# Softmax division of a windowed-attention layer: eleven of sixteen octets divided in channel rows, with the sums inverted in columns and spread by DMA

## The chip, the cores and the metric

One core of one Trainium2 chip runs the whole layer. The metric is the device time in microseconds (us), the median of the runs shown; one further execution was recorded by the hardware profiler, and every duration below comes from that one.

## What is computed

A transformer layer on shifted windows: 8 images of 16x128 tokens with 32 channels, cut into 128 windows of 4x32 = 128 tokens, 4 heads of 8 channels. All is fp32. Cut to what matters:

```
y    = layernorm(x) rolled by (-2,-2), cut into windows of 128 tokens
q,k,v= y @ qkv_w + qkv_b          (4 heads of 8 channels)
attn = softmax(q k^T * scale + rel_pos_bias + shift_mask)
o    = (attn @ v) @ proj_w + proj_b, rolled back
x    = x + o
out  = x + gelu(layernorm(x) @ fc1_w + fc1_b) @ fc2_w + fc2_b
```

## The kernel before, in words

The program of every engine is written out by hand as a loop over 64 **pairs** of windows (`PAIRS`), p = 0 to 63; 8 pairs (`PPI`) are an image, and 4 pairs an **octet** of eight windows (16 octets, q = 0 to 15). Below, s is the pair's place in its image, p mod 8. Each engine runs its own list in order, and semaphores join the lists; nothing else sets the order.

In pair p TensorE does, in this order: what belongs to the octet or the next image (below); on even p the transpose of 16 row maxima (`transpose_max`, L906); the weighted values of pair p-2 (L992); the bias and the scores of pair p in `ps2` (L957, L972, "second scores"); the bias and scores of pair p+5 in `ps1` (L919, L943, "first scores"). VectorE takes the row maximum of the first scores (`row_max`, L560), and `bias_s1` of the next pair waits for it, since nearly all first scores use the one buffer `ps1`. On odd p GpSimd splits a pair of maxima (`middle_max`, L433), TensorE transposes it in the next pair, ScalarE copies it to `m_rows` (L760) and SyncE sends it by DMA into `q_rows` (L289), where the second scores of pairs p+2 and p+3 read it. ScalarE exponentiates the second scores (L765), and `bias_s2` of pair p+1 waits for that, since `ps2` is one buffer too.

The weighted values of an octet gather in `pav`, in **channel rows**: partition 32h + 16i + d holds channel d of head h (d = 8 the sum of the probabilities) for window i of each pair, and the 512 columns are 4 pairs of 128 tokens. The octet q is then finished so: at p = 4q+5 ScalarE copies `pav` to `oT` (L831); at 4q+6 TensorE transposes it to tokens (`tokens_first`, four 128x128, L1094) and VectorE divides (`normalize`: reciprocal L567, product L569); at 4q+7 TensorE transposes the quotient back (`channels_first`, two 128x128, L1100) and ScalarE copies it (L822); at 4q+8 TensorE projects it (`project_out`, L1121; for the last two octets L1107) and VectorE adds it to x (`add_attention`, L579).

Around this go two layer norms for each image. The first (of image b+3) has its sums on VectorE at s = 0, mean and centring on GpSimd at s = 1, the square on ScalarE at s = 3, the sum of squares on VectorE and variance, **power** (-1/2, `power`, L403) and scaling on GpSimd at s = 5. The second (of image m, once its attention is added) has these steps at s = 4, 4, 5, 7, 7 of the following image, and its scaling, the mlp bias (L443) and its transpose on VectorE (`channels_second`, L595) at s = 0, 1 and 6 of the one after. GpSimd also makes the lowest part of q and k (`low_part`, L421) at s = 2 and 4 and adds the projection bias (L438) at s = 2; VectorE makes the remainder of q and k (`remainder`, L551) at s = 1 and 3. SyncE issues nearly all DMAs, 21 for an image, in one list. After pair 63 come the two matmuls of the mlp with gelu between them.

## Time and profile before

| | before |
|---|---|
| median of 3 runs | 213.64 us (212.81 to 215.82) |
| profiled execution | 213.55 us, of which the recorded span is 211.7 us |
| TensorE busy | 190.5 us (90% of the span), granted clock 0.992 of full speed |
| VectorE, ScalarE, GpSimd busy | 157.1, 146.6, 134.1 us (74, 69, 63%) |
| DMA | 25.61 MB |
| chain that ended last | TensorE 53%, GpSimd 13%, issue 13%, ScalarE 7%, SyncE's queue 5% |

The pair loop takes about 155 of the 212 us (its first exponential starts at 31.5 us, its last at 185.8 us). A busy share says how full an engine is, not that it bounds the time: for that, look at what an instruction waited for. The time from the start of one exponential to the next is the length of a pair.

### The profile page before, as it was taken

To read this page: it belongs to the slowest core of one execution; us is meant where nothing else is said; L and a number is where in the kernel's file an instruction comes from. 1 tells how busy PE (TensorE), PEld (TensorE's weight loads), DVE (VectorE), ACT (ScalarE), POOL (GpSimd) and SP (SyncE) were. 2 spreads that over 40 slices of the span, in tenths; PEclk is the share of its full clock that TensorE was granted. 3 is DMA by queue.
4 is the path that set the end of the run, shared out by engine and by line. 5 is a ranking of instruction groups with operands and counts; after the bars stand their busy time and mean duration, and the time that the engine had idled before them with its cause. 6 is when DMAs were issued, how large, how long until landed. Compare 5 with 4: busy or idle time off the path is not lost.

```text
span 211.7 us, 10978 instructions
## 1 busy us (share of the span) xinstructions
PE 190.5 (90%) x4768; PEld 115.9 (55%) x4768; DVE 157.1 (74%) x221; ACT 146.6 (69%) x217; POOL 134.1 (63%) x148
## 2 busy tenths in 40 slices
PE   0789869798989999999999999999999998979884
PEld 0754534456556657656665676576567654443212
DVE  3895956675768878876987888687766977657874
ACT  7555378645868588768867895877557656588883
POOL 7786399671246995999499869844762291702730
PEclk9999979999999999999999999999999999999999
DMA  6924538656433741554365236414620000000324
GB/s 187 273 65 143 172 125 246 165 174 191 137 119 105 217 141 60 176 155 132 107 182 161 81 112 177 127 62 152 207 58 5 8 5 6 3 0 3 150 99 152
DMA packets 24296, 25.61 MB, mean 121 GB/s; under 512 B 3556, under 2 KB 21732, under 8 KB 24164
## 3 DMA queue, kind: packets, MB, share of 16 engines
q1 hardware_dynamic: 23496, 24.16, 37.3%
q10 hardware_dynamic: 752, 0.74, 1.3%
q8 instruction: 38, 0.62, 1.2%
q14 instruction: 10, 0.08, 0.1%
HBM read 16.24 MB, written 8.39 MB: 116 GB/s over the span
## 4 chain that ended last, share of the span: by engine, by line
PE 53%; POOL 13%; issue 13%; ACT 7%; SPq 5%; DVE 4%; DMA 3%; POOLq 0%; DVEq 0%; ACTq 0%
PE pav L992 10%; PE ps L957 9%; PE ps L972 7%; POOL rstd L403 4%; SPq L213 4%; PE ps L943 4%; PE ps L919 4%; PE ps L1010 3%; POOL parts L421 3%; PE pq L1094 3%; PE pq L880 2%; PE pq L1100 2%; ACT prob L765 2%; DMA X<-x_tok 2%; ACT q_rows L770 2%
## 5 line engine op out<-in xcount | busy, mean ns | idle before, releaser
L560 DVE TENSOR_REDUCE m_parts<-ps 128x8 f32<-128x1024 f32 x64 | 78.1, 1222 | 31.7 <-PE ps L943 31.4
L765 ACT ACTIVATE prob<-ps 128x1024 f32<-128x1024 f32 x64 | 65.5, 1024 | 34.9 <-PE ps L972 33.6
L403 POOL TENSOR_TENSOR rstd<-var,neghalf 128x16 f32<-128x16 f32 x16 | 47.4, 2963 | 8.2 <-DVE var L525 7.3
L992 PE MATMUL pav<-prob,va 128*32 128x128 f32 x1024 | 42.2, 278 | 0.2 <-issue 0.2
L957 PE MATMUL ps<-rel_j,id_b 96*32 96x512 bf16 x512 | 40.2, 380 | 2.2 <-DVE m_parts L560 0.9
L972 PEld LDWEIGHTS ps<-q_rows,k_rows 64*64 64x64 bf16 x1024 | 16.9, 106 | 27.0 <-issue 22.4
L992 PEld LDWEIGHTS pav<-prob,va 128*32 128x32 f32 x1024 | 24.8, 109 | 9.5 <-ACT prob L765 4.6
L972 PE MATMUL ps<-q_rows,k_rows 64*64 64x128 bf16 x1024 | 27.6, 224 | 1.8 <-DMA q_rows<-m_rows 1.6
L943 PEld LDWEIGHTS ps<-k_rows,q_rows 64*64 64x64 bf16 x1024 | 22.7, 108 | 6.5 <-issue 0.6
L943 PE MATMUL ps<-k_rows,q_rows 64*64 64x128 bf16 x1024 | 25.6, 217 | 0.0
L919 PE MATMUL ps<-rel_i,ident_b 64*64 64x512 bf16 x256 | 25.3, 383 | 0.0
L433 POOL TENSOR_TENSOR m_parts<-m_parts 128x16 bf16<-128x16 f32 x32 | 7.0, 218 | 23.6 <-DVE m_parts L560 23.5
L421 POOL TENSOR_TENSOR parts<-rest,parts 128x512 bf16<-128x512 f32 x15 | 17.3, 1159 | 3.2 <-ACT parts L748 3.2
L957 PEld LDWEIGHTS ps<-rel_j,id_b 96*32 96x32 bf16 x512 | 13.4, 97 | 5.7 <-ACT prob L765 4.1
L413 POOL TENSOR_TENSOR yn<-xc,rstd 128x512 f32<-128x512 f32 x13 | 13.9, 1070 | 1.0
L395 POOL TENSOR_TENSOR xc<-X,mean 128x512 f32<-128x512 f32 x12 | 12.6, 1047 | 1.7 <-DVE yn L540 0.8
L383 POOL TENSOR_SCALAR mean<-ssum 128x16 f32<-128x16 f32 x11 | 2.8, 257 | 16.8 <-DVE ssum L507 16.2
L760 ACT ACTIVATE m_rows<-pq 32x128 bf16<-32x128 f32 x32 | 8.2, 255 | 7.3 <-PE pq L906 7.0
L507 DVE TENSOR_REDUCE ssum<-X 128x16 f32<-128x512 f32 x16 | 10.9, 683 | 2.9 <-DMA X<-x_tok 2.6
L551 DVE SCALAR_TENSOR_TENSOR rest<-pq,qk_bias,parts 128x512 f32<-128x512 f32 x14 | 10.4, 746 | 3.2 <-ACT parts L742 3.2
L519 DVE TENSOR_REDUCE vsum<-sq 128x16 f32<-128x512 f32 x16 | 10.8, 676 | 0.9 <-ACT sq L731 0.7
L742 ACT ACTIVATE parts<-pq,qk_bias 128x512 bf16<-128x512 f32 x14 | 9.6, 684 | 2.6 <-PE pq L880 2.3
(128 smaller groups left out, 309.4 us busy)
## 6 DMA issues: line engine op xcount, KB each, us to landing
slots<-parts SPq DMA_DIRECT2D x21, 256.0 KB, 3.0
q_rows<-slots SPq DMA_DIRECT2D x42, 128.0 KB
k_rows<-slots SPq DMA_DIRECT2D x40, 128.0 KB
X<-x_tok SPq DMA_DIRECT2D x8, 256.0 KB, 4.0
y_tok<-res SPq DMA_DIRECT2D x7, 256.0 KB, 2.0
q_rows<-m_rows SPq DMA_DIRECT2D x32, 8.0 KB
bias_parts<-rel_parts SPq DMA_DIRECT2D x3, 128.0 KB
slots<-parts SPq DMA_DIRECT2D x3, 128.0 KB, 3.5
```

The lines of the kernel that those rows point to most:

```text
L395: pool.tensor_tensor(per_window(xc[:, i, :]), per_window(img(n)), mean[:, i, :].unsqueeze(2).to_broadcast([128, WPI, C]), ALU.subtract).th ...
L403: pool.tensor_tensor(rstd[:, i, :], var[:, i, :], neghalf[:], ALU.pow).then_inc(rstd_done[i], 1)
L413: pool.tensor_tensor(per_window(yn[:, i, :]), per_window(xc[:, i, :]), rstd[:, i, :].unsqueeze(2).to_broadcast([128, WPI, C]), ALU.mult).t ...
L421: pool.tensor_tensor(parts[:, n % 2, LOW, u, :], rest[:, u, :], parts[:, n % 2, MID, u, :], ALU.subtract).then_inc(lo_done, 1)
L507: dve.tensor_reduce(ssum[:, i, :], per_window(img(n)), AX.X, ALU.add).then_inc(sum_done[i], 1)
L560: dve.tensor_reduce(dst, first_home(j)[:].rearrange("p (a u n) -> p a u n", u=2, n=TOK), AX.X, ALU.max, negate=True).then_inc(max_done, 1)
L765: act.activation(prob[:, j % NPROB, :], ps2[:], ACT.Exp).then_inc(exp_done, 1)
L919: pe.matmul(home[64 * c:64 * (c + 1), 512 * e:512 * (e + 1)], ident_b[64 * e:64 * (e + 1), 64 * e:64 * (e + 1)], rel_i[64 * e:64 * (e + 1) ...
L943: mm = pe.matmul(home[64 * c:64 * (c + 1), 512 * e + at:512 * e + at + TOK], q_rows[64 * e:64 * e + 64, b % NBUF, half], k_rows[64 * e:64 ...
L957: pe.matmul(ps2[32 * c:32 * (c + 1), 512 * e:512 * (e + 1)], id3_b[0:96, :], rel_j[0:96, c, e].unsqueeze(2).to_broadcast([96, 2, 2, TOK]), ...
L972: mm = pe.matmul(ps2[64 * c:64 * (c + 1), 512 * e + at:512 * e + at + TOK], k_rows[64 * e:64 * e + 64, b % NBUF, half], q_rows[64 * e:64 * ...
L992: mm = pe.matmul(pav[32 * h:32 * (h + 1), 128 * (j % 4):128 * (j % 4 + 1)], va[:, b % 2, at:at + 32], prob[:, j % NPROB, src:src + 128], s ...
```

## The change

The first eleven octets (`BY_ROWS` = 11, q = 0 to 10) are divided where they lie, in channel rows. After the exponential of p = 4q+5 ScalarE issues a DMA that takes the 8 rows of sums from `oT` (8 x 512) into 128 partitions x 32 (`sums_col`). VectorE inverts them at 4q+7 (`invert_sums`). SyncE writes the reciprocals to DRAM at 4q+7 (`write_recs`) and at 4q+8 reads them back so that each row fills the 16 partitions of its head and window (`spread_recs`, 128 x 512). VectorE multiplies at 4q+11 (`scale_values`, 128x512, both inputs in SBUF), and at 4q+12 TensorE projects from the product with sixteen 32-column matmuls (`project_rows`, K = 128, 64 moving columns) and VectorE adds to x. So tokens_first, channels_first, both normalize instructions and ScalarE's second copy are gone for them, and x is complete four pairs later. Octets 11 to 15 keep the old way, always with the two full matmuls of L1107 (before: octets 14 and 15 only).

For images 0 to 4 the second norm starts at p = 8(m+2) instead of 8(m+1)+4: sums, mean and centring at s = 0, the square at s = 1, sum of squares, variance and power at s = 3, scaling at s = 4, transpose and mlp bias at s = 7. Image 5 keeps its start at p = 52, but its transpose comes at p = 59 and its mlp bias at p = 57.

```
+BY_ROWS = 11
@@ swin_kernel @@
+        def second_begin(m):
+            return PPI * (m + 2) if 2 * m + 1 < BY_ROWS else PPI * (m + 1) + 4
+        def second_due(p, steps):
+            return [m for m in range(B - 2) if p - second_begin(m) == steps]
+        def octet_at(p, steps, rows):
+            q, r = divmod(p - steps, 4)
+            return r == 0 and (0 <= q < BY_ROWS if rows else BY_ROWS <= q < OCTETS)
@@ sync @@
+            def write_recs(q):
+                sp.wait_ge(rcol_done, q + 1)
+                after(sp, d_wide[q % 2], 16 * (q // 2))
+                sp.dma_start(sum_scratch[q % 2], rec_col[:, q % 2, :]).then_inc(d_recs[q % 2], 16)
+            def spread_recs(q):
+                sp.wait_ge(d_recs[q % 2], 16 * (q // 2 + 1))
+                after(sp, scaled_done, q - 1)
+                sp.dma_start(rec_wide[:, q % 2, :],
+                             sum_scratch[q % 2].unsqueeze(1).to_broadcast([8, 16, 512])).then_inc(d_wide[q % 2], 16)
...
+                if octet_at(p, 7, True):
+                    write_recs((p - 7) // 4)
+                if octet_at(p, 8, True):
+                    spread_recs((p - 8) // 4)
@@ gpsimd @@
-                if s == 0 and 0 <= b - 2 < B - 2:
-                    scale(second_norm(b - 2))
-                if s == 1 and 0 <= b - 2 < B - 2:
-                    add_mlp_bias(b - 2)
...
-                if s == 4 and 0 <= b - 1 < B - 2:
-                    mean_of(second_norm(b - 1))
-                    center(second_norm(b - 1), b - 1)
+                for m in second_due(p, 3):
+                    variance_of(second_norm(m))
+                    power(second_norm(m))
                 if s == 4 and n < B:
                     low_part(n, 1)
+                for m in second_due(p, 4):
+                    scale(second_norm(m))
+                for m in second_due(p, 0):
+                    mean_of(second_norm(m))
+                    center(second_norm(m), m)
...
+                for m in second_due(p, 7 if p < PAIRS - PPI else 5):
+                    add_mlp_bias(m)
@@ vector @@
+            def invert_sums(q):
+                dve.wait_ge(d_sums[q % 2], 16 * (q // 2 + 1))
+                after(dve, d_recs[q % 2], 16 * (q // 2))
+                dve.reciprocal(rec_col[:, q % 2, :], sums_col[:, q % 2, :]).then_inc(rcol_done, 1)
+            def scale_values(q):
+                dve.wait_ge(d_wide[q % 2], 16 * (q // 2 + 1))
+                after(dve, proj_done, q)
+                dve.tensor_tensor(scaled[:], oT[:, q % 2, :], rec_wide[:, q % 2, :], ALU.mult).then_inc(scaled_done, 1)
...
-                if p % 4 == 0 and 0 <= (p - 8) // 4 < OCTETS:
+                if octet_at(p, 12, True):
+                    add_attention((p - 12) // 4)
+                if octet_at(p, 8, False):
                     add_attention((p - 8) // 4)
+                if octet_at(p, 7, True):
+                    invert_sums((p - 7) // 4)
+                if octet_at(p, 11, True):
+                    scale_values((p - 11) // 4)
...
-                if p % 4 == 2 and 0 <= (p - 6) // 4 < OCTETS:
+                if octet_at(p, 6, False):
                     normalize((p - 6) // 4)
@@ scalar @@
+                if octet_at(p, 5, True):
+                    q = (p - 5) // 4
+                    act.wait_ge(oT_done, q + 1)
+                    after(act, rcol_done, q - 1)
+                    act.dma_start(sums_col[:, q % 2, :], oT[HD:128:16, q % 2, :]).then_inc(d_sums[q % 2], 16)
...
-                if s == 5 and 0 <= b - 1 < B - 2:
-                    square(second_norm(b - 1))
+                for m in second_due(p, 1):
+                    square(second_norm(m))
@@ tensor @@
-            def project_out(q):
...
+            def project_rows(q):
+                pe.wait_ge(scaled_done, q + 1)
...
+                for j in range(4):
+                    for c in range(4):
+                        at = 128 * j + 32 * c
+                        mm = pe.matmul(Q0[32 * c:32 * (c + 1), 64 * j:64 * (j + 1)], scaled[:, at:at + 32], P("wpr"),
+                                       start=True, stop=True)
+                mm.then_inc(proj_done, 1)
...
+                if octet_at(p, 12, True):
+                    project_rows((p - 12) // 4)
```

How this moves instructions is seen in each engine's list. VectorE, from the row maximum of s = 2 to the one of s = 3. Before (pairs 26 and 27; the row maximum is L560, and the reciprocal and product ahead of it belong to s = 2):

```order
L567 RECIPROCAL rec<-pq 128x32 [waits on_done,otok_done]
L569 TENSOR_TENSOR onorm<-pq,rec 128x256 [waits rec_done]
L560 TENSOR_REDUCE m_parts<-ps 128x2x2x2 [waits s1_done]
L551 SCALAR_TENSOR_TENSOR rest<-pq,qk_bias,parts 128x512 [waits hi_done,lo_done]
L560 TENSOR_REDUCE m_parts<-ps 128x2x2x2 [waits mT_done,s1_done]
L579 TENSOR_TENSOR X<-X,pq 128x2x4x32 [waits xpb_done,proj_done]
```


The same place in the change (the row maximum is L592; `rec_col` is invert_sums, `scaled` is scale_values, `rest` the remainder, `vsum` the second norm's sum of squares):

```order
L592 TENSOR_REDUCE m_parts<-ps 128x2x2x2 [waits s1_done]
L598 RECIPROCAL rec_col<-sums_col 128x32 [waits d_recs1,d_sums1]
L603 TENSOR_TENSOR scaled<-oT,rec_wide 128x512 [waits proj_done,d_wide0]
L583 SCALAR_TENSOR_TENSOR rest<-pq,qk_bias,parts 128x512 [waits hi_done,lo_done]
L551 TENSOR_REDUCE vsum<-sq 128x16 [waits rstd_done1,sq_done1]
L592 TENSOR_REDUCE m_parts<-ps 128x2x2x2 [waits mT_done,s1_done]
```


Between the two row maxima one instruction has become four, and the two of s = 2 are gone.

GpSimd, from the maxima of one odd pair to the next ones. Before, from s = 5 (image b+3's first norm: `var`, `rstd`, `yn`) over the split of maxima of s = 7 (`m_parts`, L433) to that of s = 1:

```order
L389 TENSOR_SCALAR var<-vsum 128x16 [waits rstd_done0,vsum_done0]
L403 TENSOR_TENSOR rstd<-var,neghalf 128x16 [waits yn_done0,var_done0]
L413 TENSOR_TENSOR yn<-xc,rstd 128x512 [waits yTp_done0,xc_done0,rstd_done0]
L433 TENSOR_TENSOR m_parts<-m_parts 128x2x8 [waits mT_done,max_done]
L389 TENSOR_SCALAR var<-vsum 128x16 [waits rstd_done1,vsum_done1]
L403 TENSOR_TENSOR rstd<-var,neghalf 128x16 [waits yn_done1,var_done1]
L413 TENSOR_TENSOR yn<-xc,rstd 128x512 [waits yT2_done,xc_done1,rstd_done1]
L433 TENSOR_TENSOR m_parts<-m_parts 128x2x8 [waits mT_done,max_done]
```


In the change, from the split of maxima of s = 3 (L464) over s = 5 to s = 7; the rows marked yn_done1 are the second norm's, `parts` is low_part:

```order
L464 TENSOR_TENSOR m_parts<-m_parts 128x2x8 [waits mT_done,max_done]
L420 TENSOR_SCALAR var<-vsum 128x16 [waits rstd_done1,vsum_done1]
L434 TENSOR_TENSOR rstd<-var,neghalf 128x16 [waits yn_done1,var_done1]
L452 TENSOR_TENSOR parts<-rest,parts 128x512 [waits d_scr_lo,mid_done]
L444 TENSOR_TENSOR yn<-xc,rstd 128x512 [waits yT2_done,xc_done1,rstd_done1]
L464 TENSOR_TENSOR m_parts<-m_parts 128x2x8 [waits mT_done,max_done]
L420 TENSOR_SCALAR var<-vsum 128x16 [waits rstd_done0,vsum_done0]
L434 TENSOR_TENSOR rstd<-var,neghalf 128x16 [waits yn_done0,var_done0]
L444 TENSOR_TENSOR yn<-xc,rstd 128x512 [waits yTp_done0,xc_done0,rstd_done0]
L464 TENSOR_TENSOR m_parts<-m_parts 128x2x8 [waits mT_done,max_done]
```


The second norm's power now stands between the splits of s = 3 and s = 5 with low_part and the scaling behind it; before it stood between those of s = 7 and s = 1 with only the scaling behind it.

## Rows read from the trace of the kernel before

**Rows 1.** Page: busy us (share of the span) and instructions of each engine

```profile
PE 190.5 (90%) x4768; PEld 115.9 (55%) x4768; DVE 157.1 (74%) x221; ACT 146.6 (69%) x217; POOL 134.1 (63%) x148
```

**Rows 2.** Timeline, 96.7 to 102 us, ScalarE and TensorE (start us, us, engine, line, form, [idle before])

```profile
96.76 1.02 ACT L765 ACTIVATE prob<-ps 128x1024 f32<-128x1024 f32 x1 [0.20 <-PE ps L972]
...
97.08 0.66 PE L1094 MATMUL pq<-par,oT 128*128 128x128 f32 x4
...
97.67 0.66 PE L992 MATMUL pav<-prob,va 128*32 128x128 f32 x16
...
99.16 1.02 ACT L765 ACTIVATE prob<-ps 128x1024 f32<-128x1024 f32 x1
...
99.48 0.44 PE L1100 MATMUL pq<-par,onorm 128*128 128x128 f32 x2
...
101.32 1.02 ACT L765 ACTIVATE prob<-ps 128x1024 f32<-128x1024 f32 x1 [0.86 <-PE ps L972]
...
101.63 0.46 PE L1121 MATMUL pq<-par,onT 64*64 64x64 f32 x16
```

**Rows 3.** Timeline near the end of the pair loop, ScalarE, exponentials of two plain pairs

```profile
176.75 1.02 ACT L765 ACTIVATE prob<-ps 128x1024 f32<-128x1024 f32 x1 [0.86 <-PE ps L972]
...
178.84 1.02 ACT L765 ACTIVATE prob<-ps 128x1024 f32<-128x1024 f32 x1 [0.92 <-PE ps L972]
```

**Rows 4.** Timeline, 74 to 152.1 us, first and last of 33 exponentials (pairs 16 and 48)

```profile
74.27 1.02 ACT L765 ACTIVATE prob<-ps 128x1024 f32<-128x1024 f32 x1
...
152.06 1.02 ACT L765 ACTIVATE prob<-ps 128x1024 f32<-128x1024 f32 x1 [1.35 <-PE ps L972]
```

**Rows 5.** Timeline, 106.5 to 109.1 us, VectorE: a pair with three extra instructions

```profile
106.53 1.23 DVE L560 TENSOR_REDUCE m_parts<-ps 128x8 f32<-128x1024 f32 x1 [0.75 <-PE ps L943]
107.67 0.35 DVE L567 RECIPROCAL rec<-pq 128x32 f32<-128x32 f32 x1
...
109.02 1.19 DVE L560 TENSOR_REDUCE m_parts<-ps 128x8 f32<-128x1024 f32 x1
```

**Rows 6.** Costliest groups on the page (line engine op, shapes xcount | busy, mean ns | idle)

```profile
L551 DVE SCALAR_TENSOR_TENSOR rest<-pq,qk_bias,parts 128x512 f32<-128x512 f32 x14 | 10.4, 746 | 3.2 <-ACT parts L742 3.2
...
L519 DVE TENSOR_REDUCE vsum<-sq 128x16 f32<-128x512 f32 x16 | 10.8, 676 | 0.9 <-ACT sq L731 0.7
```

**Rows 7.** Timeline, VectorE and GpSimd: a squared sum, the power and what follows

```profile
105.47 1.16 POOL L421 TENSOR_TENSOR parts<-rest,parts 128x512 bf16<-128x512 f32 x1
...
148.95 0.67 DVE L519 TENSOR_REDUCE vsum<-sq 128x16 f32<-128x512 f32 x1
...
150.00 2.93 POOL L403 TENSOR_TENSOR rstd<-var,neghalf 128x16 f32<-128x16 f32 x1
...
153.01 1.05 POOL L413 TENSOR_TENSOR yn<-xc,rstd 128x512 f32<-128x512 f32 x1
...
154.02 0.22 POOL L433 TENSOR_TENSOR m_parts<-m_parts 128x16 bf16<-128x16 f32 x1
```

**Rows 8.** Timeline, 145.7 to 148 us: from a maximum's transpose to the next row maximum

```profile
145.79 0.09 PEld L906 LDWEIGHTS pq<-ident_b,m_parts 128*32 128x32 bf16 x1 [0.35 <-POOL m_parts L433]
...
147.81 1.22 DVE L560 TENSOR_REDUCE m_parts<-ps 128x8 f32<-128x1024 f32 x1
```

**Rows 9.** Timeline, 48 us: TensorE behind a maximum that GpSimd's power held up

```profile
48.16 0.09 PEld L906 LDWEIGHTS pq<-ident_b,m_parts 128*32 128x32 bf16 x1 [1.32 <-POOL m_parts L433]
```

**Rows 10.** Timeline, 183.6 to 185.6 us: GpSimd and a VectorE instruction with two SBUF inputs

```profile
183.69 1.29 POOL L443 TENSOR_TENSOR X<-X,par 128x512 f32<-128x512 f32 x1
183.83 1.71 DVE L540 TENSOR_TENSOR yn<-xc,rstd 128x512 f32<-128x512 f32 x1 [0.89 <-POOL rstd L403]
```

**Rows 11.** Timeline: DMA issues on ScalarE's queue, and a wait for the row of maxima

```profile
31.99 1.19 ACTq L213 DMA_DIRECT2D k_rows<-slots  x2
...
154.06 2.11 SPq L289 DMA_DIRECT2D q_rows<-m_rows  x2
...
156.26 0.26 PEld L972 LDWEIGHTS ps<-q_rows,k_rows 64*64 64x64 bf16 x16 [0.60 <-DMA q_rows<-m_rows]
```

112 lines of the change are left out of this document (58 added, 54 removed).

## The prediction

> **What bounds the kernel now.** I read the engine totals first (TensorE 90% busy [rows 1]), then the chain of waits, then the timeline pair by pair, because a busy share does not say what ends a pair. A pair that carries nothing extra takes 2.09 us from one exponential to the next [rows 3]: exponential (1.02), bias into `ps2`, second scores, exponential. No saving on TensorE gets below this loop. A pair with tokens_first (0.59 from its start to the weighted values behind it) takes 2.40, the one with channels_first (0.44 with its tail) takes 2.16 [rows 2]. So TensorE sets most pairs, but only narrowly: of about 1.0 us of transposes in an octet, 0.31 + 0.07 = 0.38 is above the loop.
>
> Two other lists are nearly as tight. VectorE's row maximum starts its next instruction 1.14 us after its own start, and the first scores of the next pair wait for it. With three extras the spacing is 2.49 us, and the row maximum then starts with no idle time [rows 5]: more than about 0.9 us of extras in one pair makes VectorE the bound of that pair. GpSimd's power takes 2.93 us, and the next split of maxima stands behind it; at 48 us TensorE waited 1.32 us for such a split [rows 9]. From pair 16 to pair 48 four images take 77.79 us, 19.45 each [rows 4].
>
> **What is removed.** Eleven times the transposes: 11 x 0.38 = 4.2 us at most off the path, half at s = 2 and 3, half at s = 6 and 7. ScalarE's second copy lies beside other work: nothing.
>
> **The new projection.** 32 passes of 64 columns in four column groups: as many columns as the weighted values' 16 passes of 128. L992 lasts 0.66 with its tail, L1121 0.46 [rows 2]. I take 0.47, against L1121's 0.4: +0.07, bounds 0 and +0.2. It sits in s = 0 and 4.
>
> **VectorE, s = 3.** In front of one row maximum there now stand invert_sums, scale_values, the remainder and the second norm's squared sums. Prices: reciprocal at most 0.35 [rows 5], product as the remainder 0.70 to 0.75, remainder 0.75, squared sums 0.68 [rows 6], each 0.06 less when they follow closely. From the row maximum of s = 2 to the end of the squared sums: 1.14 + 0.35 + 0.70 + 0.75 + 0.68 less overlaps = 3.45 us, where a pair took 2.16.
>
> **GpSimd behind it.** Variance and power wait for those squared sums. Before, from their end (149.62) to the end of the split (154.24) it was 4.62 us with only the scaling in between; now low_part stands there too, 1.16 long and 1.11 with the overlap [rows 7]. So the split of s = 5 ends 5.73 us after the squared sums. TensorE asks for it at the start of s = 6, two pairs of about 2.2 us later: 4.1 us. It stalls some 1.6 us, in each image. Queued behind it in TensorE's list are weighted values, second scores and the next first scores, so everything waits. This is the mechanism of [rows 9]. The same power at s = 7 and 1 before had two free pairs behind it.
>
> **One image, summed.** Squared sums' start of the chain 3.45; power and split 5.73; from the split to the row maximum of s = 6 2.02 and 0.05 for the semaphore, 2.07 [rows 8]; then four pairs to the next row maximum of s = 2. In these: at s = 7 reciprocal, product and transpose; at s = 0 the sum into x and now both norms' sums (0.41 + 2 x 0.68), spacing 2.8; then 1.3 until the first scores may start, 0.7 for them, and the bare 2.1. The power of the first norm starts behind the late split and holds GpSimd until 4.4 us after it, when the yn that s = 0 transposes is ready. With TensorE alone this gives 10.3.
>
> VectorE's product has two inputs in SBUF, and a row shows what that means: a like instruction began 0.14 us after GpSimd's L443, lasted 1.71 where the remainder of the same size lasts 0.75 [rows 6], and ended 0.56 after it [rows 10]. scale_values is due at s = 7 about 3.5 us after the split, amid power and scaling, and would wait up to 0.9: 10.6. I take 10.4. The Trainium skill (SBUF — State Buffer, "two separate sides") says that a VectorE instruction with two SBUF inputs and a GpSimd one lock each other out for the whole instruction; this trace agrees, and the rule speaks against the change, since the old quotient read PSUM; with the lock in every image (10.6) the total below would be 0.8 higher, without it (10.3) 0.4 lower.
>
> Sum 3.45 + 5.73 + 2.07 + 10.4 = 21.65 against 19.45: +2.2 us. The 19.45 holds small hesitations of TensorE, part of which fall into the new waits; I take +2.0 (a choice), bounds +1.3 and +2.6. It applies to images with a second norm at s = 3, a remainder and a low_part: pairs 16 to 47, four times. **+8.0.**
>
> **Pairs 48 to 63.** Octets 10 and 11 are both projected at p = 52: 0.47 and 0.60 (four passes as tokens_first) against 0.4, +0.7 in a pair at the loop's bound. The split needed at p = 54 now has image 4's power and scaling and image 5's mean and centring before it: +0.6. At p = 58 image 4's mlp bias (1.29, the L443 of [rows 10]) stands between image 5's power and the split: +0.8. The wider projections at 56 and 60 add 0.4, and 48 and 50 save 0.4. **+2.1.** The mlp behind them is unchanged.
>
> **Pairs 0 to 15.** Pair 14 loses 0.4 and pair 8 some 0.3, image 0's norm leaves GpSimd; but SyncE's list is behind here, and one more issue ahead of a row of maxima costs its 0.6. **0**, bounds -1 and +1.
>
> **DMA, hidden.** Issues cost 0.6 each [rows 11]. ScalarE's starts while the exponential runs, as at 31.99 (0.45 into it), and ends with it. SyncE gets 4 more in an image, 2.4 us, in a list that once kept TensorE waiting 0.60 for its row [rows 11]; behind spread_recs at s = 4 stand the scatters and gathers, behind write_recs at s = 7 the last gathers and the row of maxima. The longer image gives it that time back: nothing, or up to 0.6 an image where the stall at s = 6 does not come. The sums have from the exponential of s = 1 to 1.14 after the row maximum of s = 2, over 3 us, and the row of maxima needed 2.2 from issue to its use (154.06 to 156.26 [rows 11]). The wide rows have over two pairs more. Cover gone, each late us is a us, for VectorE's row maximum stands behind the wait.
>
> **Total.** 213.55 (its own time, 0.09 under the median) + 8.0 + 2.1 + 0 = 223.7 us.
>
> **Rivals.**
> - *The saving comes through* (chance 0.20). If neither VectorE's heap nor GpSimd's split ends a pair last, 11 x 0.38 = 4.2 is gained and about 1.5 lost at p = 52 to 60: 210.9. For it: both engines are idle 26 and 37% of the span [rows 1]. Against: the idle time is in other pairs, and both lists are in order. It decides if the split of s = 5 is there within 4.1 us of the squared sums. Were the whole 1.0 us of an octet on the path, it would be 202.6; the loop of 2.09 forbids that. This rival holds the faster side (0.08) and 0.12 just below no change.
> - *Only VectorE's heap* (0.12). The split is in time, because low_part or the power is shorter or starts earlier: s = 3 costs 1.2, s = 7 and 0 some 0.3, s = 2 and 6 give back 0.6, the remainder being a TensorE that waits less elsewhere: about +0.6 an image, 213.6 + 2.4 + 2.1 = 218, or down to 214.
> - *The sums come late* (0.08). The first DMA writes 128 pieces of 128 bytes while gathers fly. Took it 4 us, s = 3 would grow by 0.8 and everything behind it: 227.
> - *The forecast* (0.60): 218.5 to 227.
>
> **Numbers.** Over 2% (4.3 us) is about what a measurement of this kernel can tell from no change. Faster 0.08; within 2% 0.19 (0.12 of the first rival, 0.07 of the second and the forecast's lower edge); slower 0.73. The range from 214 to 229 leaves out the first rival's 0.20. The forecast's own range is 218.5 to 227.
>
> **What would show it.** In the changed profile: (1) TensorE's L962 waiting for GpSimd's m_parts L464 by over 1 us once in each of four images; (2) the row maximum of s = 3 some 3.4 us behind that of s = 2, with no idle time; (3) images of 21 to 22 us between pairs 16 and 48; (4) two or more scale_values longer than 1 us beside GpSimd; (5) pair 52 at 2.9; (6) few waits of VectorE for the two DMAs. Wrong would be: bare pairs of 2.1 at s = 6, a DMA named as what the reciprocal or the product waits for, or pairs 48 to 63 no longer than before.

## The result, and the profile after

| | before | changed | ratio, with its 95% interval |
|---|---|---|---|
| median of 4 runs each | 214.56 us (212.81 to 215.82) | 230.61 us (229.87 to 231.03) | 1.0751 [1.0705, 1.0797] |
| forecast | | 223.7 us (214 to 229) | 1.047 |

Some executions of a kernel are over 1.5% longer than its fastest, most of them at a lower granted clock; the ratios leave them out, the medians do not, and the recorded executions of e3, e9, e16 and e18 below are of that kind.

The change is slower, as forecast, but by 16.05 us where 10.1 were forecast. The profiled execution of the changed kernel took 231.03 us (span 229.2, granted clock 0.978). Its engine totals and its slices, where before had [rows 1]:

```profile
PE 190.8 (83%) x4842; PEld 112.6 (49%) x4842; DVE 160.5 (70%) x221; ACT 143.9 (63%) x206; POOL 137.8 (60%) x148
PEclk9999979999799988999999999999999999999999
DMA packets 28872, 28.88 MB, mean 126 GB/s; under 512 B 6724, under 2 KB 24900, under 8 KB 28740
```

TensorE is busy as long as before (190.5 us) in a span 17.5 us longer, so the difference is waiting. The transposes and projections did get shorter, 16.4 us of busy time where they had 25.0, but other groups last longer, in part at the lower clock shown in the last section. A pair is numbered by the exponential that ends it. The length of the stretches, from exponential to exponential, tells where:

| pairs | before | changed | difference | forecast |
|---|---|---|---|---|
| 0 to 16 | 42.73 | 45.21 | +2.5 | 0 |
| 16 to 24, 24 to 32 | 19.38, 19.80 | 23.77, 22.47 | +4.4, +2.7 | +2.0 each |
| 32 to 40, 40 to 48 | 19.45, 19.16 | 21.16, 21.68 | +1.7, +2.5 | +2.0 each |
| 48 to 63 | 33.76 | 37.46 | +3.7 | +2.1 |
| after 63 | 25.88 | 25.82 | 0 | 0 |

The two ends of the four images (before: [rows 4]), in the changed kernel's timeline of ScalarE:

```profile
76.84 1.02 ACT L812 ACTIVATE prob<-ps 128x1024 f32<-128x1024 f32 x1 [1.18 <-PE ps L1028]
...
165.92 1.02 ACT L812 ACTIVATE prob<-ps 128x1024 f32<-128x1024 f32 x1 [0.94 <-PE ps L1028]
```

89.08 us for four images, 22.27 each (before 19.45; forecast 21.45).

**The forecast chain is there.** VectorE and GpSimd of the changed kernel at pairs 34 to 38, start, length, engine, line, and in brackets the idle time ahead and what ended it:

```profile
128.28 1.23 DVE L592 TENSOR_REDUCE m_parts<-ps 128x8 f32<-128x1024 f32 x1 [0.87 <-PE ps L999]
129.42 0.34 DVE L598 RECIPROCAL rec_col<-sums_col 128x32 f32<-128x32 f32 x1
129.68 0.63 DVE L603 TENSOR_TENSOR scaled<-oT,rec_wide 128x512 f32<-128x512 f32 x1
130.23 0.74 DVE L583 SCALAR_TENSOR_TENSOR rest<-pq,qk_bias,parts 128x512 f32<-128x512 f32 x1
130.89 0.67 DVE L551 TENSOR_REDUCE vsum<-sq 128x16 f32<-128x512 f32 x1
131.48 1.21 DVE L592 TENSOR_REDUCE m_parts<-ps 128x8 f32<-128x1024 f32 x1
```

```profile
131.93 2.93 POOL L434 TENSOR_TENSOR rstd<-var,neghalf 128x16 f32<-128x16 f32 x1
134.83 1.16 POOL L452 TENSOR_TENSOR parts<-rest,parts 128x512 bf16<-128x512 f32 x1
135.95 1.05 POOL L444 TENSOR_TENSOR yn<-xc,rstd 128x512 f32<-128x512 f32 x1
136.96 0.22 POOL L464 TENSOR_TENSOR m_parts<-m_parts 128x16 bf16<-128x16 f32 x1
```

```profile
137.23 0.09 PEld L962 LDWEIGHTS pq<-ident_b,m_parts 128*32 128x32 bf16 x1 [1.69 <-POOL m_parts L464]
```

The heap on VectorE from row maximum to end of the squared sums is 3.28 us (3.45 forecast), from there to the end of the split 5.62 (5.73), and TensorE waits 1.69 (1.6). The same wait is 1.55, 1.69, 1.69 and 1.21 us in the four images. Pairs 32 to 40, which show nothing else, take 21.16 us. Pairs 40 to 48 take 21.68 with the shortest of the four waits, a row 0.42 late, and 1.40 us in which TensorE stood idle with nothing released (last section); pairs 24 to 32 hold 2.03 us of such idle time.

**What the forecast did not have.** TensorE's weight loads of the second scores, waiting for the row of maxima that SyncE sends, and SyncE's list ahead of one of these:

```profile
60.22 0.26 PEld L1028 LDWEIGHTS ps<-q_rows,k_rows 64*64 64x64 bf16 x16 [2.06 <-DMA q_rows<-m_rows]
...
76.37 0.26 PEld L1028 LDWEIGHTS ps<-q_rows,k_rows 64*64 64x64 bf16 x16 [1.35 <-DMA q_rows<-m_rows]
...
83.44 0.26 PEld L1028 LDWEIGHTS ps<-q_rows,k_rows 64*64 64x64 bf16 x16 [2.74 <-DMA q_rows<-m_rows]
```

```profile
68.05 3.00 SPq L219 DMA_DIRECT2D q_rows<-slots  x3
71.16 3.03 SPq L219 DMA_DIRECT2D k_rows<-slots  x3
...
79.24 0.54 SPq L311 DMA_DIRECT2D value_sums<-rec_col  x1
79.87 0.54 SPq L219 DMA_DIRECT2D q_rows<-slots  x1
80.50 0.69 SPq L219 DMA_DIRECT2D k_rows<-slots  x1
81.24 0.57 SPq L305 DMA_DIRECT2D q_rows<-m_rows  x1
81.90 0.62 SPq L316 DMA_DIRECT2D rec_wide<-value_sums  x1
```

That row was ready at 75.67 us (ScalarE's copy), went out at 81.24 and was there at 83.44. The same six gathers before the change:

```profile
65.49 2.44 SPq L213 DMA_DIRECT2D q_rows<-slots  x3
68.03 1.83 SPq L213 DMA_DIRECT2D k_rows<-slots  x3
```

All waits for such rows sum to 8.9 us from 28 us on; before it was 3.6. Five of the changed kernel's six such waits come before 84 us, ahead of the first wait for the split at s = 6 (93.60). SyncE also waits in its list for the reciprocals, 6.6 us in five waits ahead of the write, and no row is late right behind these. VectorE waits for the sums besides:

```profile
120.16 0.35 DVE L598 RECIPROCAL rec_col<-sums_col 128x32 f32<-128x32 f32 x1 [0.83 <-DMA sums_col<-oT]
```

### The profile page after: what moved, and what is told of

It is laid out like the page before. It is cut to its first block, busy times and chain, and to the rows that moved or that the text cites. A ratio compares the mean times of both kernels' runs of the same rounds, so it can differ in the third digit from the quotient of the medians.

```text
span 229.2 us, 11158 instructions
## 1 busy us (share of the span) xinstructions
PE 190.8 (83%) x4842; PEld 112.6 (49%) x4842; DVE 160.5 (70%) x221; ACT 143.9 (63%) x206; POOL 137.8 (60%) x148
## 3 DMA queue, kind: packets, MB, share of 16 engines
HBM read 19.16 MB, written 8.57 MB: 121 GB/s over the span
## 4 chain that ended last, share of the span: by engine, by line
issue 39%; POOL 31%; PE 16%; ACT 5%; DMA 4%; DVE 2%; SPq 1%; POOLq 1%; DVEq 0%; ACTq 0%
POOL rstd L434 9%; POOL m_parts L464 4%; POOL xc L426 4%; POOL X L469 4%; POOL yn L444 3%; PE ps L1066 3%; DMA slots<-parts 3%; POOL parts L452 2%; POOL X L474 2%; PE ps L1105 2%; PE pav L1048 2%; DMA X<-x_tok 2%; ACT q_rows L817 1%; PE ps L1013 1%; POOL mean L414 1%
## 5 line engine op out<-in xcount | busy, mean ns | idle before, releaser
L592 DVE TENSOR_REDUCE m_parts<-ps 128x8 f32<-128x1024 f32 x64 | 77.9, 1219 | 44.0 <-PE ps L999 43.9
L1013 PE MATMUL ps<-rel_j,id_b 96*32 96x512 bf16 x512 | 40.9, 389 | 4.7 <-ACT prob L812 2.6
L1048 PEld LDWEIGHTS pav<-prob,va 128*32 128x32 f32 x1024 | 25.4, 110 | 9.0 <-ACT prob L812 3.4
L464 POOL TENSOR_TENSOR m_parts<-m_parts 128x16 bf16<-128x16 f32 x32 | 10.7, 335 | 29.2 <-DVE m_parts L592 29.2
L975 PE MATMUL ps<-rel_i,ident_b 64*64 64x512 bf16 x256 | 25.8, 391 | 0.2 <-DVE m_parts L592 0.2
L1013 PEld LDWEIGHTS ps<-rel_j,id_b 96*32 96x32 bf16 x512 | 12.4, 97 | 12.1 <-ACT prob L812 10.8
L962 PE MATMUL pq<-ident_b,m_parts 128*32 128x128 bf16 x32 | 7.2, 224 | 9.3 <-POOL m_parts L464 9.2
L444 POOL TENSOR_TENSOR yn<-xc,rstd 128x512 f32<-128x512 f32 x13 | 13.9, 1071 | 0.6
L539 DVE TENSOR_REDUCE ssum<-X 128x16 f32<-128x512 f32 x16 | 10.6, 677 | 2.8 <-DMA X<-x_tok 2.6
```

The lines of the kernel that those rows point to most:

```text
L444: pool.tensor_tensor(per_window(yn[:, i, :]), per_window(xc[:, i, :]), rstd[:, i, :].unsqueeze(2).to_broadcast([128, WPI, C]), ALU.mult).t ...
L464: pool.tensor_tensor(max_part(k, 1), full_max(k), max_part(k, 0), ALU.subtract).then_inc(mmid_done, 1)
L592: dve.tensor_reduce(dst, first_home(j)[:].rearrange("p (a u n) -> p a u n", u=2, n=TOK), AX.X, ALU.max, negate=True).then_inc(max_done, 1)
L975: pe.matmul(home[64 * c:64 * (c + 1), 512 * e:512 * (e + 1)], ident_b[64 * e:64 * (e + 1), 64 * e:64 * (e + 1)], rel_i[64 * e:64 * (e + 1) ...
L1013: pe.matmul(ps2[32 * c:32 * (c + 1), 512 * e:512 * (e + 1)], id3_b[0:96, :], rel_j[0:96, c, e].unsqueeze(2).to_broadcast([96, 2, 2, TOK]), ...
L1048: mm = pe.matmul(pav[32 * h:32 * (h + 1), 128 * (j % 4):128 * (j % 4 + 1)], va[:, b % 2, at:at + 32], prob[:, j % NPROB, src:src + 128], s ...
```

## The experiments

Each run below is compared with runs of the kernel before on the same chip, so ratios are to be compared, not microseconds of different tables. "Rows" are TensorE's waits for rows of maxima, "split" those for GpSimd's split, "wide" VectorE's waits for sums or wide reciprocals, each from 28 us to the last exponential and summed over the waits over 0.3 us (wide: 0.1).

| run | median us | ratio [95%] | rows | split | wide |
|---|---|---|---|---|---|
| changed | 230.61 | 1.0751 [1.0705, 1.0797] | 8.9 | 11.1 | 1.2 |
| e1_norm_alone | 220.16 | 1.0306 [1.0240, 1.0373] | 5.9 | 9.7 | |
| e2_sums_first | 230.0 | 1.0799 [1.0732, 1.0866] | 9.9 | 4.4 | 4.0 |
| e3_short_power | 229.72 | 1.0667 [1.0578, 1.0756] | 8.5 | 5.0 | 8.2 |
| e4_act_dma | 235.26 | 1.0999 [1.0909, 1.1090] | 3.9 | 7.4 | 8.8 |
| e8_norm_one_image_later | 229.18 | 1.0713 [1.0635, 1.0791] | 5.5 | 7.3 | 7.2 |
| e9_late_invert | 242.86 | 1.1270 [1.1185, 1.1356] | 11.9 | 4.9 | 15.4 |
| e5n_narrow_spread | 225.44 | 1.0503 [1.0407, 1.0598] | 8.7 | 7.0 | 0 |
| e10_no_dmas | 222.31 | 1.0408 [1.0334, 1.0483] | 4.6 | 4.7 | 0 |
| e12_no_dmas_no_heap | 220.98 | 1.0286 [1.0200, 1.0373] | 3.3 | 5.9 | 0 |
| e13_product_behind_max | 229.73 | 1.0732 [1.0606, 1.0859] | 13.9 | 5.9 | 1.5 |
| e15_transfers_on_before | 221.7 | 1.0304 [1.0225, 1.0382] | 13.4 | 4.4 | |
| e16_changed_no_dmas | 225.27 | 1.0465 [1.0368, 1.0561] | | | |
| e17_no_dmas_one_pair_earlier | 220.11 | 1.0172 [1.0022, 1.0322] | 2.6 | 6.3 | 0 |
| e18_narrow_on_before | 227.34 | | 16.2 | 3.2 | |
| e19_sums_only_on_before | 215.69 | 1.0057 [1.0013, 1.0100] | 4.2 | 3.1 | |
| e20_product_one_pair_earlier | 238.91 | 1.1152 [1.1039, 1.1264] | 7.7 | 4.6 | 19.8 |

The kernel before has 3.6, 4.1 and 0 us of these.

### Is it GpSimd and VectorE? Four runs that relieve one list each

**e1_norm_alone**: the kernel before with nothing but the second norm at its new places.

```
-                if s == 7 and 0 <= b - 1 < B - 2:
-                    square_sums(second_norm(b - 1))
+                for m in second_due(p, 3):
+                    square_sums(second_norm(m))
```

(and the other steps of the norm likewise.)

> The kernel before, with nothing of the division changed, but with the second norm of images 0 to 5 at the places of the change (sums at s=0, squared sums and power at s=3, scaling at s=4). Theory GpSimd (the power in front of the split of maxima of s=5 is the main cost): the split comes 5.7 us after the squared sums, TensorE asks for it after about 5 us (tokens_first stands in front), so it stalls about 0.8 us in each of four images and some in pairs 54 and 58: 217 to 219 us. Theory VectorE (only the heap with the two new instructions costs): the four stalls are absent, 213 to 215 us. Theory DMA (the new transfers cost): 214 us too.

Ratio 1.0306, above what each theory gave: moving one norm costs 6.5 us, without any new work. The wait for the split stands at s = 6 in each image, 1.04 to 1.23 us:

```profile
110.66 0.09 PEld L913 LDWEIGHTS pq<-ident_b,m_parts 128*32 128x32 bf16 x1 [1.04 <-POOL m_parts L439]
```

**e2_sums_first**: in the changed kernel the squared sums of images 0 to 3 go ahead of everything else of s = 3, so that GpSimd may start its power earlier by the reciprocal, the product and the remainder, 1.5 us.

```
+                for m in second_due(p, 3) if p < PAIRS - 2 * PPI else ():
+                    square_sums(second_norm(m))
                 if octet_at(p, 12, True):
                     add_attention((p - 12) // 4)
```

> The changed kernel with one move on VectorE: for images 0 to 3 the second norm's squared sums stand first in the list of s=3 instead of behind reciprocal, product and remainder. VectorE's work up to the row maximum is the same. Theory GpSimd: the power starts 1.7 us earlier, the stall at s=6 (1.4 to 1.7 us, four times) is gone, about 6 us less: 224 to 225 us. Theory VectorE: the heap of 3.4 us in front of the row maximum is as high as before, 229 to 231 us. Theory DMA: 230 us.

The wait at s = 6 is gone (pairs of 2.09), and no time is gained: VectorE now reaches its reciprocal early and waits for the sums (1.40, 0.74, 0.51, 0.97 us), pairs s = 4 take 2.9 to 3.7 us, and two rows of maxima come 2.43 and 2.28 late.

**e3_short_power**: the power of these images replaced by a product (the second norm of images 0 to 3 is therefore not computed).

```
-neghalf[:], ALU.pow).then_inc(rstd_done[i], 1)
+neghalf[:], ALU.mult if i == 1 and 1 <= seq <= 4 else ALU.pow).then_inc(rstd_done[i], 1)
```

> The changed kernel with the second norm's power of images 0 to 3 replaced by a product of the same shape (so the variance is not turned into 1/sqrt in these images; nothing else is left out). It takes 2.7 us of GpSimd's time away right there. Theory GpSimd: stall at s=6 gone, and the first norm's power and the port conflict at s=7 come earlier too: 6 to 8 us less, 222 to 225 us. Theory VectorE or DMA: 229 to 231 us.

The same: the power of 2.93 us is gone from four images, the waits for the split fall from 11.1 to 5.0 us, and the time falls by 0.8%, which the intervals do not tell from none. The waits for transfers on VectorE rise from 1.2 to 8.2 us.

**e4_act_dma**: the write and the spread are issued by ScalarE, behind the exponentials of 4q+7 and 4q+9, instead of SyncE.

```
-                if octet_at(p, 7, True):
-                    write_recs((p - 7) // 4)
-                if octet_at(p, 8, True):
-                    spread_recs((p - 8) // 4)
```

> The changed kernel with the write to DRAM and the spread issued by ScalarE (after the exponentials of pairs 4q+7 and 4q+9) instead of SyncE. Bytes and sizes are the same. Theory SyncE's list (two more issues in front of the rows of maxima): TensorE's waits for these rows (6.2 us in all, and the two stretches of half clock behind them) go back to the 1.6 us of before: 4 to 6 us less, 225 to 227 us. If it is the transferred bytes that make the rows late, or nothing of the DMA matters: 229 to 231 us.

The late rows of maxima go from 8.9 to 3.9 us, so SyncE's list was what delayed them. But the spread leaves one pair later, the product waits for it (1.74, 1.89 and so on, 8.6 us in all, and 0.2 for the sums), and the kernel is 2.5% slower still.

What follows from the four: the sum of the prediction had the right chain, and there is a second one, as long, hidden behind it. It runs through the transfers.

### The other half of the change, and the transfers

**e8_norm_one_image_later**: the changed kernel, with the second norm of images 0 to 3 at the old places of the image, eight pairs later.

```
         def second_begin(m):
+            if m < 4:
+                return PPI * (m + 2) + 4
```

(with square sums and power at s = 7, scaling, mlp bias and transpose at s = 0, 1, 6 of the next image.)

> The changed kernel, with the second norm of images 0 to 3 put exactly eight pairs later than in the kernel before: all its steps lie at the places of the image where they lay before (sums s = 4, square s = 5, sum of squares and power s = 7, scaling s = 0, mlp bias s = 1, transpose s = 6). The division in rows is untouched. This is the other half of the run that moved the norm alone (+6.4 us). If the two halves of the change add up, 230.6 - 6.4 = 224.2 us (223 to 226), no split of maxima is waited for over 1 us at s = 6, and what is left over 213.7 (about +10) is the price of the division itself. If the late sums take the place of the late split whatever GpSimd does, as in the three runs that relieved one list: 228 to 231. If all of the excess were GpSimd's: 214 to 218.

Ratio 1.0713: the halves cost 3.1% and 7.1% alone and 7.5% together. Both runs have the later norm of images 4 and 5, however, which lies in pairs 48 to 63 and costs 2.2 us (1.0%) there in e1. Without this double count the halves come to about 9.2%, still more than the 7.5%: they hide each other in part. "All of it is GpSimd's" falls, and so does "they add up". The waits moved to VectorE. Here the sums left while SyncE's transfers were flying (ScalarE's and SyncE's issues, then VectorE):

```profile
113.11 0.60 ACTq L904 DMA_DIRECT2D sums_col<-oT  x1
```

```profile
109.20 0.61 SPq L318 DMA_DIRECT2D rec_wide<-value_sums  x1
109.91 0.40 SPq L296 DMA_DIRECT2D slots<-parts  x1
110.40 1.86 SPq L219 DMA_DIRECT2D q_rows<-slots  x3
112.36 1.83 SPq L219 DMA_DIRECT2D k_rows<-slots  x3
```

```profile
119.10 0.35 DVE L608 RECIPROCAL rec_col<-sums_col 128x32 f32<-128x32 f32 x1 [2.30 <-DMA sums_col<-oT]
```

```profile
DMA  6799999999899988998559699999689875444389
```

16 KB took 5.99 us from issue to use. The last line is the busy share, in tenths, of the 16 DMA engines in 40 slices of 113 to 119 us: they are full. Over the octets where VectorE waited, the sums took 4.2 to 6.0 us.

**e10_no_dmas**: e8 without the three transfers; reciprocal and product read constants.

```
-                    act.dma_start(sums_col[:, q % 2, :], oT[HD:128:16, q % 2, :]).then_inc(d_sums[q % 2], 16)
...
-                if octet_at(p, 7, True):
-                    write_recs((p - 7) // 4)
-                if octet_at(p, 8, True):
-                    spread_recs((p - 8) // 4)
```

> The kernel e8_norm_one_image_later without the three transfers of the division: the reciprocal reads and the product multiplies by constants that were stored once at the start (the division itself is left out). All work of VectorE, TensorE, ScalarE and GpSimd stays. If the transfers (waits for the sums, SyncE's list, traffic) are what the division costs, this loses nearly all of the +10 us left in e8: 213 to 216. If VectorE's heap and the projection's place are what it costs, it stays within 2 us of e8: 222 to 225. My sum counted the transfers at 0 and the heap and projection at about +1 to +3 without the norm's places.

229.18 to 222.31 us: the transfers are 6.9 us of e8's 15.3, less than the first theory there asked for, far more than the second.

**e16_changed_no_dmas**: the same edit on the changed kernel itself.

> The changed kernel as it is, without the three transfers of the division: reciprocal and product use constants stored once at the start (the division itself is left out). All places of the second norm stay as changed. This is the kernel that the sum of the prediction describes, since the sum put the transfers at 0: by that sum 223.7 us (images of 21 to 22 us). If the transfers cost the changed kernel what they cost its relative with the norm at the old places (6.9 us): 223 to 225, and then the whole miss of the prediction is the transfers. If GpSimd's and VectorE's part was mis-sized too: 226 or more, or under 221.

Ratio 1.0465 [1.0368, 1.0561]; the prediction's 223.7 over its 213.55 is 1.0475. Without the transfers the changed kernel takes what the sum said. With them it is 1.0751, so they cost 2.9%, some 6.1 us (1.8% to 3.9% by the two intervals). (The one recorded execution of e16 had a granted clock of 0.66 throughout, so it gives no stretches.)

**e15_transfers_on_before**: the transfers alone, added to the kernel before, moving constants that nobody reads.

```
+                if p % 4 == 3 and 0 <= (p - 7) // 4 < 11:
+                    write_recs((p - 7) // 4)
+                if p % 4 == 0 and 0 <= (p - 8) // 4 < 11:
+                    spread_recs((p - 8) // 4)
...
+                    act.dma_start(sums_col[:, q % 2, :], o_const[HD:128:16, :]).then_inc(d_sums[q % 2], 16)
```

> The kernel before with the three transfers of the division added at the changed kernel's places and sizes (11 octets; constants are moved and nothing reads them), so that no engine of the computation waits for them. It shows what the issues in ScalarE's and SyncE's lists and the traffic cost by themselves. If a transfer costs only where VectorE waits for it (7.2 us of such waits in e8_norm_one_image_later, none in the kernel before): 213 to 215. If longer lists and traffic delay rows of maxima and TensorE: 217 to 221. My sum said 0.

+3.0%, 6.5 us, with no engine waiting for them. The lines of the second scores on its page and the place in the timeline:

```profile
L1006 PE MATMUL ps<-q_rows,k_rows 64*64 64x128 bf16 x1024 | 27.4, 223 | 9.2 <-DMA q_rows<-m_rows 8.6
```

```profile
118.55 0.53 SPq L303 DMA_DIRECT2D value_sums<-rec_col  x1
119.18 0.54 SPq L219 DMA_DIRECT2D q_rows<-slots  x1
119.81 0.55 SPq L219 DMA_DIRECT2D k_rows<-slots  x1
120.41 0.57 SPq L295 DMA_DIRECT2D q_rows<-m_rows  x1
...
123.22 0.29 PEld L1006 LDWEIGHTS ps<-q_rows,k_rows 64*64 64x64 bf16 x12 [2.46 <-DMA q_rows<-m_rows]
```

The row copied at 115.99 us went out 4.4 us later. The same row of the kernel before:

```profile
113.09 0.27 ACT L760 ACTIVATE m_rows<-pq 32x128 bf16<-32x128 f32 x1 [0.45 <-PE pq L906]
...
115.46 3.50 SPq L289 DMA_DIRECT2D q_rows<-m_rows  x2
...
118.04 0.42 PE L972 MATMUL ps<-q_rows,k_rows 64*64 64x128 bf16 x16
```

It went out 2.4 us after its copy and was used 2.6 us after that, without a wait; of these 2.6 the way itself takes 2.2 (81.24 to 83.44 above; 2.8 in e15, with more traffic). So the kernel before had at most 0.4 us left on this row, which s = 2 reads, with SyncE's list 2 us behind. The six rows of s = 2 from pair 10 to pair 50 go out 2.2 us after the end of their copy on average, in e15 3.7. The issues of the twelve gathers ahead of each last 8.7 us on average in both, and the two added ones 1.1 us in most places, so it is the two more issues that cost the cover. The longer pairs of e15 are the ones that end with s = 2: 3.95, 3.77, 2.57, 4.66, 3.33 and 3.69 us from pair 10 to pair 50, where before had 3.41, 2.40, 2.40, 2.41, 2.40 and 2.58.

**e18_narrow_on_before** and **e5n_narrow_spread**: an eighth of the spread's columns, on e15 and on e8 (there the quotient is wrong outside 64 columns).

```
-                sp.dma_start(rec_wide[:, q % 2, :],
-                             sum_scratch[q % 2].unsqueeze(1).to_broadcast([8, 16, 512])).then_inc(d_wide[q % 2], 16)
+                sp.dma_start(rec_wide[:, q % 2, 0:64],
+                             sum_scratch[q % 2][:, 0:64].unsqueeze(1).to_broadcast([8, 16, 64])) \
+                    .then_inc(d_wide[q % 2], 16)
```

> The kernel e15_transfers_on_before (the kernel before with the three transfers added and unused: 1.030 times the kernel before, +6.5 us), its spread cut to 64 of 512 columns. Same issues, an eighth of the spread's bytes. If SyncE's list is what delays the rows of maxima: still +5 to +7. If the bytes on the DMA engines do: +1 to +3.

> The kernel e8_norm_one_image_later, with the spread cut to 64 of 512 columns; the product uses these 64 for all eight blocks (the division is therefore wrong outside the first block: this part is left out). All instructions, issues and waits stay, seven eighths of the spread's 256 KB an octet are gone. If the bytes matter (full DMA engines delay the row of maxima, the sums and TensorE's instructions): 3 to 5 us under e8. If issues, order and latency matter, not bytes: within 1 us of e8.

On the kernel before the bytes are not it: 223.16 to 227.88 us in four runs, late rows 16.2 us. The runs spread too far for a ratio with an interval, but even the fastest is 1.042 times the kernel before, where e15 is 1.0304. Why it is not as fast as e15 stays open; the fewer bytes bring nothing. It is the issues. On e8 the bytes do matter: 3.7 us less, and VectorE's waits for sums and wide reciprocals are gone (7.2 to 0), while the late rows are not. Two paths, then: more issues in SyncE's list delay the rows, more bytes delay what VectorE waits for.

**e19_sums_only_on_before**: e15 without write and spread.

> The kernel e15_transfers_on_before with ScalarE's transfer of the sums alone; SyncE's write and spread are left out, so SyncE's list is that of the kernel before. If ScalarE's issue and its 128 small pieces cost nothing: within 1 us of the kernel before. If they share in the +6.5: +2 or more.

Ratio 1.0057, 1.2 us: ScalarE's issue and its 128-byte pieces are nearly free, and over 5 of the 6.5 us belong to SyncE's two transfers, by e18 to their issues and not to the spread's bytes. The Trainium skill (DMA: Bandwidth & Descriptors, "Issuing engines are not separate DMA queues") says that issuing from several engines only saves the issuing engine's time, which it calls "usually small relative to the DMA itself". In this kernel that time decides: e15's two issues last 0.53 and 0.61 us, in a list without room.

### Attempts to place the division better

**e9_late_invert**: e8 with reciprocal and write at 4q+8 and the spread at 4q+9.

> The kernel e8_norm_one_image_later, with the reciprocal of the sums and the write of the reciprocals at p = 4q+8 (not 4q+7) and the spread at 4q+9 (not 4q+8). The sums' transfer gets a pair more (2.4 us), and VectorE has one instruction less ahead of the row maximum at s = 3 and 7 and one more at s = 0 and 4. If VectorE's wait for the sums (5 to 8 us over the octets of the changed kernel's relatives) is a cost of its own: 3 to 6 us under e8. If the transfers are slow because the DMA engines are full, the wait moves on to the wide rows: no more than 1 us under e8.

Wrong on both expectations: 242.86 us. The sums are in time, and the wide reciprocals are 2.48, 3.93, 1.80, 3.41 us late. Where VectorE waits, 6.0 to 7.6 us pass from the issue of the write to the product, since the spread waits for the write.

**e20_product_one_pair_earlier**: e8 with the product at the head of 4q+10.

```
-                if octet_at(p, 11, True):
-                    scale_values((p - 11) // 4)
+                if octet_at(p, 10, True):
+                    scale_values((p - 10) // 4)
```

> The kernel e8_norm_one_image_later (229.2 us) with all its transfers, the product at the head of VectorE's pair 4q+10 instead of 4q+11, the reciprocal where it was. If the heap at s = 3 costs about 0.7 an image and the wide rows are in time: 225 to 227. The wide rows take about 3.9 us from issue, and some 4 are left: if they are late, a wait for them stands ahead of s = 2's or 6's row maximum in most octets, and it is 230 to 236.

238.91 us, more than expected, and the wide reciprocals are awaited for 18.8 us in all (the sums for 1.0):

```profile
109.27 0.69 DVE L613 TENSOR_TENSOR scaled<-oT,rec_wide 128x512 f32<-128x512 f32 x1 [3.98 <-DMA rec_wide<-value_sums]
```

**e12_no_dmas_no_heap**, **e13_product_behind_max**: reciprocal and product (e10), or the product (e8), behind the row maximum of the pair ahead.

> The kernel e10_no_dmas (222.3 us), with reciprocal and product behind the row maximum of the pair ahead (p = 4q+6 and 4q+10) instead of ahead of it (4q+7 and 4q+11); the norm is at the old places, there are no transfers (the division itself is left out). If VectorE's heap at s = 3 and 7 is what is left of the cost (pairs of 3.1 us ahead of s = 4): about 1 us less in each of five images, 217 to 219. If the projection's place at s = 4 and 0 is: within 1.5 us of 222.3.

> The kernel e8_norm_one_image_later (229.2 us), with all three transfers, and the product (not the reciprocal) behind the row maximum of p = 4q+10 instead of ahead of that of 4q+11. If VectorE's heap at s = 3 is a cost, about 0.7 us less in each of five images and the wide rows are still in time (6.2 us from issue to the product before, 5.2 now, 3.9 needed): 224 to 227. If the wide rows are late, VectorE waits for them there: 229 or more. It does not come near the kernel before in either case, since the sums are still awaited ahead of a row maximum.

Neither edit changes what it was meant to change. What stands behind one pair's row maximum stands ahead of the next pair's: VectorE's order in e12 is that of e10, and in e13 only reciprocal and product changed places. So e12 is a second measurement of e10 (1.0286 and 1.0408, which shows how far two sets of runs lie apart), and e13 is e8 again (1.0732 and 1.0713).

**e17_no_dmas_one_pair_earlier**: e10 with reciprocal and product at the heads of 4q+6 and 4q+10, where the old division stood.

> The kernel e10_no_dmas (no transfers, constants in their place: the division itself is left out; norm at the old places), with reciprocal and product at the head of VectorE's pairs 4q+6 and 4q+10 instead of 4q+7 and 4q+11, so s = 2 and 6, where the old division stood. (The run e12_no_dmas_no_heap had meant this, but the end of one pair is the head of the next, so VectorE's order stayed what it was: it is a second measurement of e10, 222.3 and 221.0 us.) If the heap of reciprocal, product and remainder ahead of s = 3's row maximum and of the projection's wait for the remainder (0.75 in each image) is what keeps pair s = 4 at 3.1 us: s = 4 falls to 2.2 to 2.5, 216 to 218.5 us in all. If it is the projection itself: 221 to 222.

220.11 us, between the two expectations. Ratio 1.0172 [1.0022, 1.0322], 1.1 and 2.4% under the two measurements of e10, but the intervals overlap, so a gain in the whole time is not shown. In the traces four images take 78.28 us (e10 79.79, e12 79.99, before 77.79). Pairs s = 4 are still 2.38 to 2.97 us. In e10 and e12 the projection there waits about 0.75 us for the remainder of s = 3, since it writes the PSUM columns that the remainder reads (the row is of e12):

```profile
104.38 0.65 PE L1176 MATMUL pq<-par,scaled 128*32 128x64 f32 x32 [0.74 <-DVE rest L592]
```

In e17 that wait is gone, but the projection starts at 101.71, just behind first scores that had waited for VectorE (one row of TensorE's weight loads):

```profile
100.99 0.11 PEld L981 LDWEIGHTS ps<-rel_i,ident_b 64*64 64x64 bf16 x4 [0.50 <-DVE m_parts L601]
```

So even with free transfers and a spread heap, the pairs without transposes (s = 2 and 3: 2.17 and 2.06) give back at s = 4 what they saved. The rest of e17's excess is in pairs 48 to 63 (37.63 us, before 33.76). No version of the division in rows beat the kernel before.

## Why the prediction was right or wrong

- **VectorE's heap and GpSimd's split, +8.0: right in kind, and about right in size.** The chain is there link by link (3.28 for 3.45, 5.62 for 5.73, 1.69 for 1.6), pairs 32 to 40, the one image that shows nothing else, take 21.16 for 21.45, and without the transfers the whole kernel is 1.0465 [1.0368, 1.0561] for 1.0475. The cost of these four images alone, without the transfers, no run shows. What I had not seen is that e2 and e3 would gain nothing by curing it.
- **"DMA, hidden": the step that failed.** "The longer image gives it that time back: nothing, or up to 0.6 an image." The transfers cost 2.9% (about 6 us). The working counted issues against the length of an image, as if SyncE's list were a sum; what counts is how late the list is when one row is due. [rows 11] held the warning, a wait of 0.60 for such a row, and I read it as one in passing. From the end of its copy to its issue the row that s = 2 reads took, in us:

  | row of pair | 10 | 18 | 26 | 34 | 42 | 50 |
  |---|---|---|---|---|---|---|
  | before | 3.1 | 0.7 | 2.3 | 2.1 | 1.7 | 3.4 |
  | e15 | 4.1 | 3.9 | 2.5 | 4.2 | 3.1 | 4.5 |
  | changed | 3.6 | 5.6 | 0.7 | 1.4 | 2.2 | 1.5 |

  From pair 26 on, the longer image did give the time back, as I had said. It did not before the first image with a wait at s = 6: rows are 2.06, 1.35 and 2.74 us late at pairs 10, 16 and 18, and pairs 10, 11, 16, 18 and 19 are together 5.2 us longer than before the change. At pair 18 SyncE needed 15.0 us from the row of s = 4 to this row, where it had needed 10.5. The two issues are 1.1 us of the difference and the twelve gathers ahead of it 3.2 (10.6 for 7.5). They take 7.7 to 8.8 us in the other five places; why they took longer here stays open.
- **"The sums have over 3 us, and the row of maxima needed 2.2": wrong size.** The row was measured in a quiet stretch. Beside gathers and the spread the sums took 4.2 to 6.0 us. In the changed kernel the waits at s = 6 cover most of it (1.2 us are seen); once they go, VectorE waits 4.0 us (e2) to 8.2 us (e3) for the transfers. The rival "the sums come late" had the right mechanism and stands at +0.8 an image, too low: it should have been tied to the split's wait, each hiding the other.
- **Pairs 0 to 15, 0: wrong,** +2.5 us. I wrote that "one more issue ahead of a row of maxima costs its 0.6" and then set it against savings. Pairs 1 and 2 are 1.3 us longer (a row 1.25 late at 36.92, 0.42 before). Pairs 10 and 11 are 1.5 us longer (a row 2.06 late at 60.22, 1.44 before), and pair 16 1.1 us; others give back 1.3. e15 alone shows +2.2 there. But e10 and e12 show +2.6 and +1.8 without the transfers, with rows 2.14 and 2.31 late at pair 4, so this stretch alone does not tell the cause.
- **Pairs 48 to 63, +2.1: too small,** +3.7. Pair 52 took 3.05 and 54 3.22, each 0.2 to 0.3 more than forecast over 2.10 and 2.41; 58 took 3.52 over 2.41 (+1.1 for +0.8); 49 took 2.90 over 2.09, which I did not have; the 0.4 to be saved at 48 and 50 came. The runs without transfers have this stretch as long (37.6 to 38.4), so it is not the transfers. e1, the norm alone, has +2.2 of it. The total of e16 fits the sum, +4.65% or 9.9 us; if 3.7 of it are here as well, at most 6.2 are left for the images, where I had 8.0. So part of the fit is probably luck, two errors that cancel; e16's trace cannot show their sizes.
- **The projection, +0.07: too small.** 32 passes last 0.65 with the tail (L1121: 0.40 to 0.46), and it waits 0.22, 0.23 and 0.39 for the remainder in the changed kernel, a semaphore that I read as old; it was, but the product and the reciprocal now stand ahead of that remainder.
- **The port lock: right.** Three products last 1.47, 1.47 and 1.60 us at s = 7, the others 0.63 to 0.74. It holds the other way too, which I had not counted: splits take 0.60 to 0.80 us instead of 0.22 when they meet a product.
- **The checks.** (1), (2), (4) and (5) came as written, (3) for two of four images. (6) held for this kernel and told little: few waits of VectorE, since TensorE's list was later still. One of the signs of being wrong came too, the transfer of the sums named as what the reciprocal waits for (0.83 us at 120.16).
- **The range** ended at 229 because no rival held two causes at once. The late sums and the late rows were priced apart, at +0.8 an image and +0.6, neither added to the forecast.

## What to carry to other kernels

In a kernel whose engines run fixed lists, price a new DMA by the margin of the next thing in the issuing engine's list: when the datum was ready, when it was issued, when it landed and when it was used. Take the landing time from the fullest stretch in which it will fly, not from a quiet one. And when two late things meet at one place, curing the first shows only the second: one ablation that gains nothing does not clear the cause it removes.
